# Perceiver layer on one NeuronCore: the value products of cross-attention in blocks of two row tiles, every second step, with a third probability buffer

## The chip, the cores and the metric

The kernel runs on one core of one Trainium2 chip. The metric is the device time of one execution in microseconds. Three runs of the kernel before gave 2969.97 us in the median (2969.86 to 2970.24). All durations below are from one further execution that the hardware profiler recorded; it took 2970.29 us, of which 2968.5 us lie between its first and last instruction (the span).

## The reference

The layer has three residual parts: cross-attention of 512 tokens against a context of 8192 rows, causal self-attention, and a gated feed-forward network on int32 codes. The change touches only the cross-attention:

```
q = x @ Wq.T ; k, v = context @ Wk.T, context @ Wv.T      # 32 heads of 32
q, k = rmsnorm(q), rmsnorm(k)                             # per head
scores = einsum('bhnd,bhmd->bhnm', q, k) * 32 ** -0.5
out = einsum('bhnm,bhmd->bhnd', softmax(scores), v)
x = x + out
```

The softmax is computed without subtracting a maximum: the kernel sums the exponentials and divides at the end.

## The kernel before

**Tiling.** The context is cut into 32 chunks of 256 rows. The 32 heads are done in two passes of 16 heads, so there are 64 *stages*, each one chunk of one pass. A stage has 8 *steps* u = 0..7: four groups g of four heads (`QUAD`), times two row tiles t of 128 context rows (`group_of(u)` gives g, t = u // 2, u % 2).

**What TensorE does in a step** (`stage` under `block.tensor`, in program order):

- the *scores block* (L1381): 12 matmuls 32*128 by 512, four heads side by side on four row strips, three split-precision terms. It waits until ScalarE has finished all four exponentials of the step before, since these read the same four PSUM banks;
- the *value block* of the step before (`times_values`, L1285): probabilities times values, four matmuls 128*32 by 512 in float32, four heads side by side on four column strips. The profile counts each as two passes (x8);
- in step 1 the *squares block* (`sums`, L1260), which adds up the squared keys of the next chunk; in step 2 two transposes (`turn_sums`, L1268) of the result;
- the *projection block* (L1231): in steps 0 to 3 twelve matmuls 128*128 by 512 for the values of the next chunk, in steps 4 to 7 twenty-four by 256 for the keys of the chunk after that.

**ScalarE** (`stage` under `block.scalar`) computes four exponentials of 128x512 in each step (L971) into `probs[u % 2]`, once the scores block is done. Around them it copies keys (L865, step 0 and 6, ahead of the exponentials), values (L855, step 2 and 4, ahead), squares keys (L871, step 0 and 6, behind) and rounds context to fp16 (L849, step 4 and 5, behind).

**VectorE** (`stage` under `block.vector`) adds each step's probabilities to the running denominators (L1200, one 128x2048 add a step), adds a group's finished value product to `att` (`add_outs`, L1159, at the head of every even step), and has the key norms (`key_norms`, a chain of small operations from L1066 on, step 2) and the low halves of keys (L1053) and context (L1023, step 5 and 6).

**Order.** Every engine's order is written out by hand. Stages 0, 1 and the last four of each pass are written out with constants; the 26 between them run in a loop over two stages, where the semaphore counts that are waited for are computed in registers. `pv_done` counts value blocks, `probs_ready` exponentials, `probs_summed` the adds, `scores_ready` the scores blocks. In the last stage of each pass and the first two groups of the next, the denominators are summed by a block of the same form as the value block (`denominators`, L1297: four matmuls 128*32 by 512 in float32, x8), copied, transposed and inverted.

The last stage's projections are absent (there is no next chunk), and so are those of steps 4 to 7 of the stage before it. After the last step come self-attention and the feed-forward network, untouched by the change.

Of the kernel before, what the change touches and what calls it, by code (L numbers as in the profile page):

```python
# [31 lines left out]
def build_perceiver(nc, x, ctx_t, wq_t, wkv_t, wqkv_t, wproj_t, wg_t, wu_t, wd_t, s_gate, s_up, s_down, out):  # L32
# [20 lines left out]
    with ExitStack() as stack:  # L53
# [29 lines left out]
        rs_key = [region(141.25 + 0.125 * b, 0.125).rearrange("p (t h) -> p t h", h=HP) for b in range(2)]  # L83
        probs = [region(142 + 8 * b, 8).rearrange("p (j n) -> p j n", n=N) for b in range(2)]
        prob_sum = region(172, 32)
# [52 lines left out]
        ps = stack.enter_context(nc.psum_tensor("ps", [P, 8, 512], F32))  # L138
        SCORES, OUTS, WORK = 0, 4, 6

# [128 lines left out]
        def group_of(u):  # L270

            return divmod(u, MT)
# [132 lines left out]
        def self_attention_and_ffn_pool(pool):  # L405
            pool.wait_ge(pv_done, STAGES * STEPS)
            pool.wait_ge(probs_summed, STAGES * STEPS)
# [426 lines left out]
        def _(act):  # L834
# [118 lines left out]
            def stage(s, b, p):  # L953
                for u in range(STEPS):
# [3 lines left out]
                    if u in (2, 4) and there(s, 1):  # L958
                        at_least(act, pv_done, s * STEPS)
                        value_copy(s + 1, 1 - b, u // 2 - 1)  # L960
# [5 lines left out]
                    act.wait_ge(scores_ready, n + 1)  # L966
                    at_least(act, pv_done, n - 1)
                    at_least(act, probs_summed, n - 1)
                    for j in range(QUAD):
                        head = QUAD * g + j  # L970
                        nc.scalar.activation(probs[u % 2][:, j], ps[:, SCORES + j, :], ACT.Exp,  # L971
                                             scale=rs_key[b][:, t, head:head + 1]).then_inc(probs_ready, 1)
# [8 lines left out]
                    if u == 6 and there(s, 2):  # L981
                        key_square(s + 2, b, 0)
                    if u in (4, 5) and there(s, 3):
                        ctx_hi(s + 3, 1 - b, u - 4)

# [7 lines left out]
        def _(dve):  # L993
# [158 lines left out]
            def add_outs(count, p, g, bank, first):  # L1152

                at_least(dve, pv_done, count * MT + MT)
                at_least(dve, outs_added, count)
                if first:
                    ins = nc.vector.tensor_copy(att[:, p * GP + g], ps[:, bank, :])
                else:
                    ins = nc.vector.tensor_tensor(att[:, p * GP + g], ps[:, bank, :], att[:, p * GP + g], ALU.add)  # L1159
                ins.then_inc(outs_added, 1)  # L1160
# [9 lines left out]
            def stage(s, b, p):  # L1170
# [3 lines left out]
                for u in range(STEPS):  # L1174
# [8 lines left out]
                    if u == 0 and there(s, 1):  # L1183
                        key_low(s + 1, 1 - b, 1)
                    if u == 1 and there(s, 1):
                        sums_copy(s + 1, 1 - b)
                    if u == 2 and there(s, 1):
                        key_norms(s + 1, 1 - b)
                    if u in (5, 6) and there(s, 3):
                        ctx_lo(s + 3, 1 - b, u - 5)  # L1190
                    if u == 7 and there(s, 2):
                        key_low(s + 2, b, 0)
                    dve.wait_ge(probs_ready, QUAD * n + QUAD)
                    acc = prob_sum[:, QUAD * g * N:QUAD * (g + 1) * N]
                    p_flat = probs[u % 2].rearrange("p j n -> p (j n)")
                    if first and t == 0:
# [17 lines left out]
        def _(pe):  # L1214
# [56 lines left out]

            def times_values(s, b, u, divided=0):

                g, t = group_of(u)
                count = s * GP + g
                if u < MT:
                    pe.wait_ge(value_out, s * MT + (t + 1))
                if t == 0:
                    at_least(pe, outs_added, count - 1)  # L1280
                    if divided:
                        pe.wait_ge(den_inverted, divided)
                for j in range(QUAD):
                    head = QUAD * g + j
                    last = nc.tensor.matmul(ps[32 * j:32 * j + 32, OUTS + g % 2, :],  # L1285
                                            values[b][:, t, head * DH1:(head + 1) * DH1], probs[u % 2][:, j],
                                            start=(t == 0), stop=(t == MT - 1))
                last.then_inc(pv_done, 1)
# [82 lines left out]
            def stage(s, b, p):  # L1371
                for u in range(STEPS):
# [11 lines left out]
                    last.then_inc(scores_ready, 1)  # L1384
                    if u >= 1:
                        g0 = (u - 1) // MT
                        divided = p * GP + g0 - 1 if last_of_pass(s) and g0 >= 2 or first_of_pass(s) and p and g0 < 2 else 0
                        times_values(s, b, u - 1, divided)
                    elif not (p == 0 and first_of_pass(s)):
                        times_values(s - 1, 1 - b, STEPS - 1)  # L1390
                    if due := denominators_due(s, u, p):
                        denominators(*due)
                    if u == 1 and there(s, 1):
                        sums(s + 1, 1 - b)
                    if u == 2 and there(s, 1):
                        turn_sums(s + 1, 1 - b)
# [17 lines left out]
            pe.wait_ge(probs_ready, QUAD * STAGES * STEPS)  # L1414
            times_values(STAGES - 1, 1, STEPS - 1)
            for g in (GP - 2, GP - 1):
# [54 lines left out]
```

## Time and profile before

| | us |
|---|---|
| median of three runs | 2969.97 |
| profiled execution | 2970.29 |
| its span | 2968.5 |
| TensorE busy | 2915.4 |
| VectorE busy | 2052.8 |
| ScalarE busy | 1838.2 |
| first scores block to last | 94.72 to 2415.19 |

A busy TensorE counts a matmul from its start to its modelled end, and matmuls overlap, so its share says only that there is always one in flight. How long a block really takes is read from the starts: from the start of one block to the start of the next.

### The profile page before, as it was taken

To read this page: it belongs to the slowest core of one execution; us is meant where nothing else is said; L and a number is where in the kernel's file an instruction comes from. 1 tells how busy PE (TensorE), PEld (TensorE's weight loads), DVE (VectorE), ACT (ScalarE), POOL (GpSimd) and SP (SyncE) were. 2 spreads that over 40 slices of the span, in tenths; PEclk is the share of its full clock that TensorE was granted. 3 is DMA by queue.
4 is the path that set the end of the run, shared out by engine and by line. 5 is a ranking of instruction groups with operands and counts; after the bars stand their busy time and mean duration, and the time that the engine had idled before them with its cause. 6 is when DMAs were issued, how large, how long until landed. Compare 5 with 4: busy or idle time off the path is not lost. (4 is left out here: it accounts for less than half of the span.)

```text
span 2968.5 us, 56800 instructions
## 1 busy us (share of the span) xinstructions
PE 2915.4 (98%) x22849; PEld 1363.0 (46%) x22849; DVE 2052.8 (69%) x2534; ACT 1838.2 (62%) x3012; POOL 27.8 (1%) x38
## 2 busy tenths in 40 slices
PE   8999999999999999999999999999999969999999
PEld 4544444444444444444444444444444424444444
DVE  7677777777777777777777777777777674456641
ACT  5666666666666666676666666666666644443640
POOL 0000000000000000000000000000000000000110
PEclk9999999999999999999999999999999989999999
DMA  4200000000000000121000000000000004001640
GB/s 182 88 30 29 28 28 28 28 28 28 28 28 32 36 31 29 44 69 61 28 28 28 28 28 28 28 28 28 28 28 28 15 8 150 36 1 58 234 149 30
DMA packets 29565, 139.21 MB, mean 47 GB/s; under 512 B 3488, under 2 KB 3488, under 8 KB 21280
## 3 DMA queue, kind: packets, MB, share of 16 engines
q1 hardware_dynamic: 29472, 137.92, 13.4%
q8 instruction: 64, 1.05, 0.2%
q14 instruction: 29, 0.24, 0.0%
HBM read 135.81 MB, written 2.10 MB: 46 GB/s over the span
## 5 line engine op out<-in xcount | busy, mean ns | idle before, releaser
L1231 PE MATMUL ps<-arena 128*128 128x256 f16 (+1 forms) x11072 | 1825.9, 320 | 8.1 <-DVE arena L1041 4.5
L971 ACT ACTIVATE arena<-ps,arena 128x512 f32<-128x512 f32 x2048 | 1239.5, 688 | 460.9 <-PE ps L1381 448.3
L1231 PEld LDWEIGHTS ps<-arena 128*128 128x128 f16 x11072 | 1042.5, 98 | 934.9 <-issue 362.3
L1200 DVE TENSOR_TENSOR arena<-arena 128x2048 f32<-128x2048 f32 x504 | 1154.0, 2290 | 301.7 <-ACT arena L971 301.7
L1285 PE MATMUL ps<-arena 128*32 128x512 f32 x4096 | 546.4, 605 | 2.3 <-DVE rden L1166 1.4
L1381 PE MATMUL ps<-arena 32*128 32x512 f16 x6144 | 423.4, 378 | 12.3 <-ACT arena L971 12.3
L1159 DVE TENSOR_TENSOR arena<-ps,arena 128x512 f32<-128x512 f32 x248 | 171.3, 691 | 196.8 <-PE ps L1285 196.7
L1381 PEld LDWEIGHTS ps<-arena 32*128 32x128 f16 x6144 | 112.8, 92 | 238.9 <-issue 158.8
L855 ACT ACTIVATE arena<-ps 128x512 f32<-128x512 f32 x128 | 76.4, 597 | 185.2 <-PE ps L1231 185.2
L1285 PEld LDWEIGHTS ps<-arena 128*32 128x32 f32 x4096 | 80.7, 108 | 220.3 <-issue 191.9
L1023 DVE SCALAR_TENSOR_TENSOR arena<-arena 128x1024 f16<-128x1024 f32 x128 | 155.5, 1217 | 7.2 <-ACT arena L849 7.2
L1053 DVE SCALAR_TENSOR_TENSOR arena<-ps,arena 128x512 f16<-128x512 f32 x128 | 87.9, 687 | 92.8 <-ACT arena L871 92.8
L865 ACT ACTIVATE arena<-ps 128x512 f16<-128x512 f32 x128 | 76.5, 597 | 107.1 <-PE ps L1231 107.1
L849 ACT ACTIVATE arena<-arena 128x1024 f16<-128x1024 f32 x128 | 136.8, 1072 | 0.0
L1018 DVE SCALAR_TENSOR_TENSOR arena<-arena 128x1024 f16<-128x1024 f32 x56 | 67.1, 1219 | 44.3 <-ACT arena L838 44.1
L468 ACT ACTIVATE arena<-arena 128x1024 f16<-128x1024 int32 x66 | 65.4, 1048 | 47.0 <-PE ps L1231 46.8
L447 ACT ACTIVATE arena<-ps,arena 128x128 f32<-128x128 f32 (+1 forms) x64 | 33.8, 527 | 74.3 <-DVE arena L539 72.5
L871 ACT ACTIVATE arena<-ps 128x512 f32<-128x512 f32 x128 | 78.6, 614 | 0.0
L557 DVE TENSOR_REDUCE code_max<-arena 128x1 f32<-128x1024 int32 x66 | 76.8, 1209 | 0.0
L537 DVE CUSTOM_DVE_ANT_0 ps<-ps,arena 128x128 f32<-128x128 f32 (+1 forms) x64 | 31.9, 498 | 59.7 <-PE ps L668 59.6
L838 ACT ACTIVATE arena<-arena 128x1024 f16<-128x1024 f32 x56 | 57.7, 1061 | 9.3 <-DMA arena<-in_wq_t 7.7
L573 DVE SCALAR_TENSOR_TENSOR arena<-ps,su,arena 128x512 f32<-128x512 f32 x22 | 16.5, 751 | 67.2 <-PE ps L1231 64.0
(95 smaller groups left out, 901.2 us busy)
## 6 DMA issues: line engine op xcount, KB each, us to landing
arena<-in_ctx_t SPq DMA_DIRECT2D x64, 1024.0 KB, 4.8
arena<-in_wqkv_t SPq DMA_DIRECT2D x24, 512.0 KB, 3.7
arena<-in_wg_t SPq DMA_DIRECT2D x22, 512.0 KB, 3.5
arena<-in_wu_t SPq DMA_DIRECT2D x22, 512.0 KB, 4.7
arena<-in_wd_t SPq DMA_DIRECT2D x22, 512.0 KB, 4.9
arena<-in_wkv_t SPq DMA_DIRECT2D x16, 512.0 KB, 12.3
arena<-in_wq_t SPq DMA_DIRECT2D x8, 512.0 KB, 9.7
arena<-in_wproj_t SPq DMA_DIRECT2D x8, 512.0 KB, 3.5
```

The lines of the kernel that those rows point to most:

```text
L557: nc.vector.tensor_reduce(code_max[:, n:n + 1], w_stage[n % 4].bitcast(I32), AX_X, ALU.max, apply_absolute_value=True).then_inc(codes_chec ...
L849: nc.scalar.activation(ctx_hl[b][0][:, 4 * half:4 * half + 4], ctx_f[:, 4 * half:4 * half + 4], ACT.Copy, scale=ACT_SCALE).then_inc(ctx_hi ...
L865: nc.scalar.activation(kT[b][0][:, 2 * half:2 * half + 2], key_bank(half, b), ACT.Copy, scale=KEY_SCALE / PROD).then_inc(key_hi, 1)
L871: nc.scalar.activation(keys_sq[:, 2 * half:2 * half + 2], key_bank(half, b), ACT.Square, scale=1.0 / PROD).then_inc(key_squared, 1)
L971: nc.scalar.activation(probs[u % 2][:, j], ps[:, SCORES + j, :], ACT.Exp, scale=rs_key[b][:, t, head:head + 1]).then_inc(probs_ready, 1)
L1023: nc.vector.scalar_tensor_tensor(ctx_hl[b][1][at], ctx_f[at], ACT_SCALE, ctx_hl[b][0][at], ALU.mult, ALU.subtract).then_inc(ctx_split, 1)
L1053: nc.vector.scalar_tensor_tensor(lo, bank, KEY_SCALE / PROD, hi, ALU.mult, ALU.subtract).then_inc(key_lo, 1)
L1159: ins = nc.vector.tensor_tensor(att[:, p * GP + g], ps[:, bank, :], att[:, p * GP + g], ALU.add)
L1200: ins = nc.vector.tensor_tensor(acc, acc, p_flat, ALU.add)
L1231: return nc.tensor.matmul(dst, left[a](d), right[b_](d), start=(i == 0), stop=last_item)
L1285: last = nc.tensor.matmul(ps[32 * j:32 * j + 32, OUTS + g % 2, :], values[b][:, t, head * DH1:(head + 1) * DH1], probs[u % 2][:, j], start ...
L1381: last = nc.tensor.matmul(ps[:, SCORES + j, :], kT[b][a][rows, g, t * P:(t + 1) * P], qT[c][rows, p * GP + g, :], start=(k == 0), stop=(k ...
```

## The change

The value products of a group's two row tiles are issued as one block of eight matmuls (x16 in the profile's count) in every even step: behind the scores block of step 2, 4 and 6 for groups 0, 1 and 2, and behind that of step 0 of the next stage for group 3. Odd steps have no value block. The squares block moves from step 1 to step 2, the two transposes from step 2 to step 3, and on VectorE the copy and the norms that go with them likewise. The probabilities of a step now live longer, so there are three buffers of 8 KB, taken in the order `PROBS_AT`. `pv_done` counts groups. The second half of the context rounding moves from step 5 to step 6 on ScalarE and from step 6 to step 7 on VectorE.

```
-        probs = [region(142 + 8 * b, 8).rearrange("p (j n) -> p j n", n=N) for b in range(2)]
+        probs = [region(142 + 8 * b, 8).rearrange("p (j n) -> p j n", n=N) for b in range(3)]
...
+        PROBS_AT = (0, 1, 2, 0, 1, 0, 2, 1)
...
# ScalarE
-                        at_least(act, pv_done, s * STEPS)
+                        at_least(act, pv_done, s * GP)
                         value_copy(s + 1, 1 - b, u // 2 - 1)
...
                     act.wait_ge(scores_ready, n + 1)
-                    at_least(act, pv_done, n - 1)
+                    at_least(act, pv_done, s * GP + (u + 1) // 2 - 1)
                     at_least(act, probs_summed, n - 1)
...
-                        nc.scalar.activation(probs[u % 2][:, j], ps[:, SCORES + j, :], ACT.Exp,
+                        nc.scalar.activation(probs[PROBS_AT[u]][:, j], ps[:, SCORES + j, :], ACT.Exp,
...
-                    if u in (4, 5) and there(s, 3):
-                        ctx_hi(s + 3, 1 - b, u - 4)
+                    if u in (4, 6) and there(s, 3):
+                        ctx_hi(s + 3, 1 - b, u // 2 - 2)
...
# VectorE
-                at_least(dve, pv_done, count * MT + MT)
+                dve.wait_ge(pv_done, count + 1)
...
-                    if u == 1 and there(s, 1):
+                    if u == 2 and there(s, 1):
                         sums_copy(s + 1, 1 - b)
-                    if u == 2 and there(s, 1):
+                    if u == 3 and there(s, 1):
                         key_norms(s + 1, 1 - b)
-                    if u in (5, 6) and there(s, 3):
-                        ctx_lo(s + 3, 1 - b, u - 5)
+                    if u in (5, 7) and there(s, 3):
+                        ctx_lo(s + 3, 1 - b, u // 2 - 2)
...
# TensorE
-            def times_values(s, b, u, divided=0):
-                g, t = group_of(u)
+            def times_values(s, b, g, divided=0):
                 count = s * GP + g
-                if u < MT:
-                    pe.wait_ge(value_out, s * MT + (t + 1))
-                if t == 0:
-                    at_least(pe, outs_added, count - 1)
-                    if divided:
-                        pe.wait_ge(den_inverted, divided)
-                for j in range(QUAD):
-                    head = QUAD * g + j
-                    last = nc.tensor.matmul(ps[32 * j:32 * j + 32, OUTS + g % 2, :],
-                                            values[b][:, t, head * DH1:(head + 1) * DH1], probs[u % 2][:, j],
-                                            start=(t == 0), stop=(t == MT - 1))
+                if g == 0:
+                    pe.wait_ge(value_out, s * MT + MT)
+                at_least(pe, outs_added, count - 1)
+                if divided:
+                    pe.wait_ge(den_inverted, divided)
+                for t in range(MT):
+                    for j in range(QUAD):
+                        head = QUAD * g + j
+                        last = nc.tensor.matmul(ps[32 * j:32 * j + 32, OUTS + g % 2, :],
+                                                values[b][:, t, head * DH1:(head + 1) * DH1],
+                                                probs[PROBS_AT[MT * g + t]][:, j], start=(t == 0), stop=(t == MT - 1))
                 last.then_inc(pv_done, 1)
...
-                    if u >= 1:
-                        g0 = (u - 1) // MT
+                    if u % 2 == 0 and u >= 2:
+                        g0 = u // 2 - 1
...
-                        times_values(s, b, u - 1, divided)
-                    elif not (p == 0 and first_of_pass(s)):
-                        times_values(s - 1, 1 - b, STEPS - 1)
+                        times_values(s, b, g0, divided)
+                    elif u == 0 and not (p == 0 and first_of_pass(s)):
+                        times_values(s - 1, 1 - b, GP - 1, (p - 1) * GP + GP - 2 if first_of_pass(s) else 0)
...
-                    if u == 1 and there(s, 1):
+                    if u == 2 and there(s, 1):
                         sums(s + 1, 1 - b)
-                    if u == 2 and there(s, 1):
+                    if u == 3 and there(s, 1):
                         turn_sums(s + 1, 1 - b)
```

**TensorE, first stage of the loop's body, step 1.** L1381 is the scores block, L1285 the value block, L1260 the squares, L1231 the projections; L280 are register computations. Before:

```order
L1381 MATMUL ps<-arena 128x512 [waits probs_ready]
L1381 MATMUL ps<-arena 128x512 x11
L280 ISA [waits value_out]
L1285 MATMUL ps<-arena 32x512 [waits outs_added]
L1285 MATMUL ps<-arena 32x512 x3
L1260 MATMUL ps<-arena 32x256 [waits key_lo]
L1260 MATMUL ps<-arena 32x256 x3
L1231 MATMUL ps<-arena 128x512 x12
```

The same place in the changed kernel (steps 1 and 2; lines are up to one apart: L1380 scores, L1284 values, L1261 squares, L1232 projections):

```order
L1380 MATMUL ps<-arena 128x512 [waits probs_ready]
L1380 MATMUL ps<-arena 128x512 x11
L1232 MATMUL ps<-arena 128x512 x12
L281 ISA
L1380 MATMUL ps<-arena 128x512 [waits probs_ready]
L1380 MATMUL ps<-arena 128x512 x11
L1277 REGISTER_ALU
L281 ISA [waits value_out]
L1284 MATMUL ps<-arena 32x512 [waits outs_added]
L1284 MATMUL ps<-arena 32x512 x7
L1261 MATMUL ps<-arena 32x256 [waits key_lo]
L1261 MATMUL ps<-arena 32x256 x3
```

Step 1 has lost its value and squares blocks; step 2 has the value block twice as long, with the squares block behind it.

**ScalarE, first stage of the loop's body, steps 4 and 5.** L971 are the exponentials, L848 and L849 the context rounding, L966 and L280 registers. Before:

```order
L966 REGISTER_ALU
L971 ACTIVATE arena<-ps,arena 128x512 [waits probs_summed,pv_done,scores_ready]
L971 ACTIVATE arena<-ps,arena 128x512 x3
L848 ISA
L849 ACTIVATE arena<-arena 128x1024 [waits ctx_loaded]
L966 REGISTER_ALU
L971 ACTIVATE arena<-ps,arena 128x512 [waits probs_summed,pv_done,scores_ready]
L971 ACTIVATE arena<-ps,arena 128x512 x3
L849 ACTIVATE arena<-arena 128x1024 [waits ctx_loaded]
```

In the changed kernel (L972 exponentials, L850 rounding):

```order
L967 REGISTER_ALU
L972 ACTIVATE arena<-ps,arena 128x512 [waits probs_summed,pv_done,scores_ready]
L972 ACTIVATE arena<-ps,arena 128x512 x3
L849 ISA
L850 ACTIVATE arena<-arena 128x1024 [waits ctx_loaded]
L967 REGISTER_ALU
L281 REGISTER_ALU [waits scores_ready]
L972 ACTIVATE arena<-ps,arena 128x512 [waits probs_summed,pv_done]
L972 ACTIVATE arena<-ps,arena 128x512 x3
```

In step 5 a second register computation stands between the wait for the scores and the first exponential; steps 3 and 7 have the same, in both stages of the loop's body, and the even steps and step 1 do not change in this respect. The rounding behind step 5 has gone to step 6. The kernel before has such a row only in step 0, where the changed kernel has it too:

```order
L966 ISA [waits key_rs_ready]
L280 REGISTER_ALU [waits scores_ready]
L971 ACTIVATE arena<-ps,arena 128x512 [waits probs_summed,pv_done]
L971 ACTIVATE arena<-ps,arena 128x512 x3
L871 ACTIVATE arena<-ps 128x512 [waits sums_ready]
```

There the register row follows the wait for the scores, as it now does in steps 3, 5 and 7.

## Rows read from the trace of the kernel before

**Rows 1.** The page, busy time of each engine: us, share of the span, instructions.
```profile
PE 2915.4 (98%) x22849; PEld 1363.0 (46%) x22849; DVE 2052.8 (69%) x2534; ACT 1838.2 (62%) x3012; POOL 27.8 (1%) x38
```

**Rows 2.** Windows: us, busy of PE, PEld, DVE, ACT, POOL; PEclk; DMA share, GB/s.
```profile
130.14:1261.65 1131.51, 1131.51 (x9761) 527.33 (x9761) 837.40 (x876) 767.61 (x1246) 0.00 (x0) 1.00 0.09 31
...
1004.14:1040.55 36.41, 36.41 (x315) 16.97 (x315) 26.83 (x29) 24.62 (x40) 0.00 (x0) 1.00 0.08 29
```

**Rows 3.** Timeline of TensorE, stage 25: start, us, engine, line, operation.
```profile
1004.14 0.83 PE L1381 MATMUL ps<-arena 32*128 32x512 f16 x12
1004.89 1.06 PE L1285 MATMUL ps<-arena 128*32 128x512 f32 x8
1005.89 2.76 PE L1231 MATMUL ps<-arena 128*128 128x512 f16 x12
1008.59 0.83 PE L1381 MATMUL ps<-arena 32*128 32x512 f16 x12
...
1013.47 0.83 PE L1381 MATMUL ps<-arena 32*128 32x512 f16 x12
...
1018.18 0.83 PE L1381 MATMUL ps<-arena 32*128 32x512 f16 x12
...
1022.63 0.82 PE L1381 MATMUL ps<-arena 32*128 32x512 f16 x12
...
1027.11 0.82 PE L1381 MATMUL ps<-arena 32*128 32x512 f16 x12
```

**Rows 4.** Timeline of TensorE, the first step of stage 0 and the next start.
```profile
94.72 0.83 PE L1381 MATMUL ps<-arena 32*128 32x512 f16 x12
...
95.65 2.42 ACT L971 ACTIVATE arena<-ps,arena 128x512 f32<-128x512 f32 x4 [0.24 <-PE ps L1381]
...
98.17 0.82 PE L1381 MATMUL ps<-arena 32*128 32x512 f16 x12
```

**Rows 5.** Timeline of TensorE, stage 31, step 4: a denominators block behind a value block.
```profile
1241.89 1.06 PE L1285 MATMUL ps<-arena 128*32 128x512 f32 x8
1242.77 1.04 PE L1297 MATMUL ps<-arena,ones 128*32 128x512 f32 x8
1243.74 0.50 PE L1231 MATMUL ps<-arena 128*128 128x256 f16 x3
```

**Rows 6.** Timeline, stage 25, step 1: weight loads of the squares inside the value block.
```profile
1009.34 1.07 PE L1285 MATMUL ps<-arena 128*32 128x512 f32 x8
...
1009.80 0.13 PEld L1260 LDWEIGHTS ps<-arena 128*32 128x32 f32 x4 [0.30 <-issue]
1010.22 0.61 PE L1260 MATMUL ps<-arena 128*32 128x256 f32 x8
```

**Rows 7.** Timeline of ScalarE, stage 25: exponentials of steps 0, 1; context rounding.
```profile
1005.15 2.42 ACT L971 ACTIVATE arena<-ps,arena 128x512 f32<-128x512 f32 x4 [0.31 <-PE ps L1381]
...
1009.47 2.42 ACT L971 ACTIVATE arena<-ps,arena 128x512 f32<-128x512 f32 x4 [1.41 <-PE ps L1381]
...
1030.29 1.07 ACT L849 ACTIVATE arena<-arena 128x1024 f16<-128x1024 f32 x1
```

**Rows 8.** Timeline of stage 63, where no projections are left.
```profile
2395.62 0.83 PE L1381 MATMUL ps<-arena 32*128 32x512 f16 x12 [1.53 <-ACT arena L971]
...
2396.50 2.42 ACT L971 ACTIVATE arena<-ps,arena 128x512 f32<-128x512 f32 x4 [0.94 <-PE ps L1381]
...
2398.97 0.83 PE L1381 MATMUL ps<-arena 32*128 32x512 f16 x12 [1.53 <-ACT arena L971]
```

**Rows 9.** Timeline of VectorE, stage 25: probability add, group add.
```profile
1008.70 2.28 DVE L1200 TENSOR_TENSOR arena<-arena 128x2048 f32<-128x2048 f32 x1
...
1024.52 0.69 DVE L1159 TENSOR_TENSOR arena<-ps,arena 128x512 f32<-128x512 f32 x1 [0.72 <-PE ps L1285]
```

**Rows 10.** Timeline of stage 63: a value block behind a wait; exponentials of step 6.
```profile
2408.27 1.82 PE L1285 MATMUL ps<-arena 128*32 128x512 f32 x8 [0.68 <-DVE rden L1166]
...
2411.64 0.69 ACT L971 ACTIVATE arena<-ps,arena 128x512 f32<-128x512 f32 x1 [1.58 <-PE ps L1381]
```

More of the change, by code:

```diff
@@ L405, in self_attention_and_ffn_pool @@
         def self_attention_and_ffn_pool(pool):
-            pool.wait_ge(pv_done, STAGES * STEPS)
+            pool.wait_ge(pv_done, STAGES * GP)
             pool.wait_ge(probs_summed, STAGES * STEPS)
@@ L1194, in stage @@
                     acc = prob_sum[:, QUAD * g * N:QUAD * (g + 1) * N]
-                    p_flat = probs[u % 2].rearrange("p j n -> p (j n)")
+                    p_flat = probs[PROBS_AT[u]].rearrange("p j n -> p (j n)")
                     if first and t == 0:
@@ L1414, in _ @@
             pe.wait_ge(probs_ready, QUAD * STAGES * STEPS)
-            times_values(STAGES - 1, 1, STEPS - 1)
+            times_values(STAGES - 1, 1, GP - 1, PASSES * GP - 2)
             for g in (GP - 2, GP - 1):
```

## The prediction

> **What bounds the kernel now.** I read the page's busy shares first, then the windows, then the timeline of one stage. The busy shares name TensorE, with 98% against 69% for VectorE and 62% for ScalarE [rows 1]. In a long stretch of full stages, 1 to 31, TensorE is busy for every microsecond, 1131.51 of 1131.51, at a granted clock of 1.00, its higher level of 2.4 GHz, while VectorE has work for 74% and ScalarE for 68% [rows 2]. So what counts there is the sum of TensorE's blocks. One stage takes 36.41 us [rows 2]; the starts of the scores blocks cut it into steps of 4.45, 4.88, 4.71 and 4.45 us with value projections and 4.48 us, four times, with key projections [rows 3].
>
> The other limit lies just below. In stage 63, without projections, TensorE waits for the exponentials: they start 0.88 us behind the scores block, run for 2.42 and the next scores block starts 0.05 after their end, so that a step takes 3.35 us [rows 8]. No step can be shorter. In the full stages the same chain needs 0.88 + 2.42 = 3.30 us of a step of 4.45 and hides [rows 3, 7]. The change brings every second step close to it.
>
> **What the new blocks cost on TensorE.** A value block costs what lies between its start and the start of the projections behind it: 1.00 us [rows 3]. The first step of stage 0 has none, and goes straight from scores to projections: it takes 3.45 us instead of 4.45 [rows 3, 4], so removing the block gives its whole 1.00 back and the change from one form of block to the other costs no more. What two value blocks in a row cost, the trace shows almost literally: in stage 31 a denominators block of the same form (128*32 by 512, float32, x8) stands behind a value block, and both take 1243.74 - 1241.89 = 1.85 us [rows 5]. Two separate ones cost 2.00. The saving for a pair is 0.15 by these rows and 0.13 if I allow for the rounding of each; I take 0.14, that is 0.56 a stage.
>
> The squares block and the two transposes keep their cost (0.43 and 0.26 us, from 4.88 and 4.71 against 4.45) and only change step [rows 3]. Expected steps on TensorE: 5.30, 3.45, 5.73, 3.71, 5.33, 3.48, 5.33, 3.48, together 35.8 to 35.9 (36.41 - 0.56 = 35.85).
>
> **What the odd steps then wait for.** In step 1 the exponentials end 3.30 us behind the start of the scores, 0.15 before TensorE wants the banks. Rows 4 show such a case: end at 95.65 + 2.42 = 98.07, next scores at 98.17, step 3.45: 0.10 of lead costs nothing. Step 3 carries the transposes and has 0.4 of lead. Steps 5 and 7 would have 0.18, but in the 52 looped stages the order has put a register computation between the wait for the scores and the first exponential. Step 0 has this already in the kernel before: there the exponentials start 1.01 behind the scores instead of 0.88 [rows 3, 7], so the price is 0.13. Steps 5 and 7 then end their exponentials at 1.01 + 2.42 = 3.43, and the next scores can start at 3.48: exactly what TensorE needs itself. Step 5 loses nothing. Behind step 7 TensorE too has a register computation between the wait for the exponentials and the first scores matmul; until now that hid in 1.1 us of lead. The profile has no row for it on TensorE. It is bounded by 0 and by the 0.13 that ScalarE pays for the like; I take 0.10, nearer to the row. That is 52 x 0.10 = 5 us lost, and up to 0.5 for step 5.
>
> **What stays hidden.** The even steps take 5.3 us or more, and their exponentials, even behind a key or value copy of 0.6, are through at 3.4 to 3.5. Behind those of step 6 now stand the square (0.6) and the second context rounding (1.07) [rows 7], 5.1 in all, before step 7 starts at 5.33. VectorE has 26.8 us of work in 35.9. Its group add (0.69) [rows 9] starts when the long value block is through, at about 2.85 of an even step, and the probability add (2.28) behind it [rows 9] ends at about 5.8. The exponentials two steps later, which need it, start at 5.33 + 3.48 + 0.88 = 9.7. If this cover of almost 4 us were gone, each late microsecond would count. The norms (2.6 us together) run at the start of step 3 and the context low half (1.22) and key low half in step 7, when VectorE would otherwise wait for exponentials until 3.3. The third buffer keeps the exponentials of an odd step clear of the long block: the block that they wait for was issued a step before. On the DMA queue the next context load is released about a step later than before and has some 20 us until it is read; SP's order is otherwise the same. Behind the final exponentials eight matmuls run instead of four, +0.85, but VectorE's last probability add takes 2.3 at the same time and its result is needed first: I count 0, at most 0.9.
>
> **The sum.** Groups whose value block lies in a step bound by TensorE: four in each of stages 0 to 61 and the first of stage 62, 249. 249 x 0.14 = 34.9. One block of 1.00 goes from such a step to one that waits for exponentials (stage 62, step 3 to 4). In stage 63 the value block of step 5 waits 0.68 for an inverse, and the exponentials of step 6 start 0.6 late behind it [rows 10]; that value block now comes a step later: 0.6. Gain 36.5, loss 5.2 + 0.3 = 5.5; net 31.0. 2970.29 - 31.0 = 2939.3. The profiled execution is 0.3 above the median of the runs, which makes 2939.0.
>
> **The rivals.**
> - *The late registers cost nothing* (TensorE's hides, or the exponentials start at 0.88 all the same). For it: both are hundredths against a lead of 0.05 to 0.18. Against it: step 0. 2939.0 - 5.5 = 2933.5.
> - *The odd steps want more lead.* If steps 5 and 7 need 0.1 more each, because TensorE has nothing queued when the scores come free, that is 52 x 0.2 = 10.4 more, 2949.4. For it: rows 4 are one case, in a stage with constants.
> - *The second row tile costs as much as the first*, as the rule on weight loads has it. Then only 1.6 us is gained and 5.5 lost: 2973.9. By the page's sentence the same figure follows. The loads inside the value block speak against it.
> - *Slower: ScalarE paces the odd steps.* With an extra delay d of the exponentials in steps 1, 3, 5 and 7, TensorE waits d less the lead beyond 0.05 (0.10, 0.37, 0.13, 0.13). At d = 0.32 the waits, 0.55 us a stage, eat the saving; only beyond that is it a loss. At d = 0.5 they are 1.27 us a stage: 52 x 1.27 = 66, less 36.5 gained, 2999.5. It would need register and semaphore rows four times as dear as in step 0.
>
> **How the numbers follow.** Forecast as worked out, 2936 to 2944: 0.58. Late registers for nothing: 0.14. More lead wanted: 0.17. No gain from the pair: 0.07. Slower: 0.04. A measurement of this kernel can tell about 0.2% from no change, 5.9 us: the first three cases are faster (0.89), the fourth is the same, the fifth slower. The range goes from a little under the second case, for a pair saving of 0.15, to a little over the third, 2931 to 2952.
>
> **What would show it.** Starts of scores blocks in a looped stage: 5.3, 3.45, 5.7, 3.7, 5.3, 3.5, 5.3, 3.6, and a stage of about 35.95. A value block of x16 that lasts 1.85 from its start to the projections. Exponentials 1.01 behind the scores in looped steps 3, 5 and 7, 0.88 in the stages with constants. TensorE waiting for L972 before looped step 0 and nowhere else in full stages. The prediction is wrong if an odd step takes over 3.6, if the x16 block takes near 2.0, if VectorE or the context loads appear among the waits of full stages, or if the granted clock in them falls under 1.00.

## The result and the profile after

The changed kernel takes 2945.12 us in the median of four runs (2941.61 to 2946.0), the kernel before 2969.91 beside it: a ratio of 0.9915, with a 95% interval of 0.9898 to 0.9932. That is faster, by 25 us where 31 were forecast (2939), and inside the range. The profiled execution took 2944.86 us, its span 2943.1.

The page's shares have hardly moved. What has moved is ScalarE's idle time: ahead of the exponentials it is 650 us (461 before), ahead of the key and value copies 76 (292 before). The odd steps are now hardly longer than their exponentials, so the copies behind them start almost at once, and the exponentials of the odd steps follow a long step. Busy line, and then from the costliest groups (busy us, mean ns, idle before):

```profile
PE 2889.4 (98%) x22849; PEld 1389.8 (47%) x22849; DVE 2045.3 (69%) x2534; ACT 1836.1 (62%) x3012; POOL 27.9 (1%) x38
...
L972 ACT ACTIVATE arena<-ps,arena 128x512 f32<-128x512 f32 x2048 | 1239.6, 689 | 649.7 <-PE ps L1380 638.9
```

Timeline of TensorE and ScalarE in stage 25, the one of [rows 3] and [rows 7] (start, us, engine, line):

```profile
991.28 0.83 PE L1380 MATMUL ps<-arena 32*128 32x512 f16 x12
992.03 1.92 PE L1284 MATMUL ps<-arena 128*32 128x512 f32 x16
992.31 2.42 ACT L972 ACTIVATE arena<-ps,arena 128x512 f32<-128x512 f32 x4 [0.41 <-PE ps L1380]
993.89 2.76 PE L1232 MATMUL ps<-arena 128*128 128x512 f16 x12
...
996.59 0.83 PE L1380 MATMUL ps<-arena 32*128 32x512 f16 x12
...
997.47 2.42 ACT L972 ACTIVATE arena<-ps,arena 128x512 f32<-128x512 f32 x4 [2.25 <-PE ps L1380]
...
1000.04 0.83 PE L1380 MATMUL ps<-arena 32*128 32x512 f16 x12
...
1005.78 0.83 PE L1380 MATMUL ps<-arena 32*128 32x512 f16 x12
...
1009.50 0.83 PE L1380 MATMUL ps<-arena 32*128 32x512 f16 x12
...
1014.84 0.83 PE L1380 MATMUL ps<-arena 32*128 32x512 f16 x12
...
1015.85 2.42 ACT L972 ACTIVATE arena<-ps,arena 128x512 f32<-128x512 f32 x4 [2.11 <-PE ps L1380]
...
1018.33 0.83 PE L1380 MATMUL ps<-arena 32*128 32x512 f16 x12
...
1023.67 0.83 PE L1380 MATMUL ps<-arena 32*128 32x512 f16 x12
...
1024.68 2.42 ACT L972 ACTIVATE arena<-ps,arena 128x512 f32<-128x512 f32 x4 [1.62 <-PE ps L1380]
...
1027.23 0.83 PE L1380 MATMUL ps<-arena 32*128 32x512 f16 x12
```

The scores blocks cut the stage into 5.31, 3.45, 5.74, 3.72, 5.34, 3.49, 5.34 and 3.56 us. The long value block takes 993.89 - 992.03 = 1.86 us to the projections. The exponentials start 0.88 behind the scores in step 1 (996.59 to 997.47), but 1.01 in step 5 (1014.84 to 1015.85) and in step 7 (1023.67 to 1024.68).

I call *middle* what lies between the first scores block and that of stage 62, step 4, and *end* what lies between that one and the last scores block. Windows (us, busy of PE, PEld, DVE, ACT, POOL; PEclk; DMA) of stage 25, of the end (the window is 0.2 us wider) and of the middle:

```profile
991.28:1027.23 35.95, 35.94 (x314) 17.39 (x315) 26.72 (x29) 24.61 (x40) 0.00 (x0) 1.00 0.08 28
2343.90:2389.10 45.20, 30.44 (x258) 7.34 (x256) 30.77 (x20) 28.42 (x47) 0.00 (x0) 0.81 0.00 1
94.51:2344.06 2249.55, 2249.14 (x19639) 1086.75 (x19638) 1673.58 (x1772) 1549.46 (x2517) 0.00 (x0) 1.00 0.09 32
```

and the end in the kernel before:

```profile
2375.40:2415.20 39.80, 24.60 (x249) 5.66 (x249) 29.20 (x19) 28.19 (x47) 0.00 (x0) 0.96 0.00 1
```

So the account is this. The middle went from 2280.7 us (94.72 to 2375.44) to 2249.6: 31.2 less. The end went from 39.8 to 45.0: 5.3 more, at a granted clock of 0.81 where it was 0.96. What lies outside the two took 0.5 more. 31.2 - 5.3 - 0.5 = 25.4, the difference of the spans.

The end is where the forecast missed. Timeline of stage 62, steps 5 to 7, of the changed kernel, and the window of step 6:

```profile
2347.42 0.83 PE L1380 MATMUL ps<-arena 32*128 32x512 f16 x12 [0.68 <-ACT arena L972]
...
2350.77 1.47 PE L1380 MATMUL ps<-arena 32*128 32x512 f16 x12 [2.53 <-ACT arena L972]
2352.17 3.64 PE L1284 MATMUL ps<-arena 128*32 128x512 f32 x16
...
2355.75 1.09 PE L1380 MATMUL ps<-arena 32*128 32x512 f16 x12
```

```profile
2350.77:2355.75 4.98, 4.98 (x30) 0.91 (x31) 2.27 (x1) 2.42 (x4) 0.00 (x0) 0.50 0.00 0
```

With no projections left, TensorE runs a scores block of 0.83 in step 5 and then waits 2.53 us. The scores block behind that wait takes 1.47 and the long value block 3.64, almost twice its 1.92: the granted clock is 0.50 there, the lower of its two levels, 1.2 GHz. 1.4 + 3.6 is more than the 3.35 us that the exponentials ask for, so the step takes 4.98. The end has five such waits, and the long blocks behind them take 3.64, 3.24, 2.70, 1.92 and 3.38 us: the clock fell behind most of them, not behind all.

### The profile page after: what moved, and what is told of

The parts are those of the page before. It is cut to its first block, busy times and chain, and to the rows that moved or that the text cites. A ratio compares the mean times of both kernels' runs of the same rounds, so it can differ in the third digit from the quotient of the medians.

```text
span 2943.1 us, 56930 instructions
## 1 busy us (share of the span) xinstructions
PE 2889.4 (98%) x22849; PEld 1389.8 (47%) x22849; DVE 2045.3 (69%) x2534; ACT 1836.1 (62%) x3012; POOL 27.9 (1%) x38
## 4 chain that ended last, share of the span: by engine, by line
PE 97%; DVE 2%; ACT 1%; issue 0%; DMA 0%; ACTq 0%; DVEq 0%
PE ps L1232 60%; PE ps L1284 16%; PE ps L1380 13%; PE ps L669 1%; PE ps L1318 1%; PE ps L690 1%; PE ps L1261 1%; PE ps L1269 1%; PE ps L680 0%; ACT arena L972 0%; PE ps L1224 0%; PE ps L1296 0%; DVE bn L1030 0%; DVE arena L515 0%; DVE ps L514 0%
## 5 line engine op out<-in xcount | busy, mean ns | idle before, releaser
L1232 PE MATMUL ps<-arena 128*128 128x256 f16 (+1 forms) x11072 | 1826.7, 320 | 8.1 <-DVE arena L1042 4.5
L972 ACT ACTIVATE arena<-ps,arena 128x512 f32<-128x512 f32 x2048 | 1239.6, 689 | 649.7 <-PE ps L1380 638.9
L1232 PEld LDWEIGHTS ps<-arena 128*128 128x128 f16 x11072 | 1041.1, 98 | 859.4 <-issue 285.4
L1284 PE MATMUL ps<-arena 128*32 128x512 f32 x4096 | 497.8, 604 | 2.5 <-ACT arena L972 2.5
L1380 PE MATMUL ps<-arena 32*128 32x512 f16 x6144 | 425.1, 379 | 13.7 <-ACT arena L972 13.3
L1284 PEld LDWEIGHTS ps<-arena 128*32 128x32 f32 x4096 | 107.7, 110 | 267.8 <-issue 261.8
L1380 PEld LDWEIGHTS ps<-arena 32*128 32x128 f16 x6144 | 114.5, 93 | 241.2 <-issue 96.1
L850 ACT ACTIVATE arena<-arena 128x1024 f16<-128x1024 f32 x128 | 137.7, 1078 | 0.0
L839 ACT ACTIVATE arena<-arena 128x1024 f16<-128x1024 f32 x56 | 57.8, 1061 | 10.5 <-DMA arena<-in_wq_t 8.7
```

The source lines that it names most:

```text
L850: nc.scalar.activation(ctx_hl[b][0][:, 4 * half:4 * half + 4], ctx_f[:, 4 * half:4 * half + 4], ACT.Copy, scale=ACT_SCALE).then_inc(ctx_hi ...
L972: nc.scalar.activation(probs[PROBS_AT[u]][:, j], ps[:, SCORES + j, :], ACT.Exp, scale=rs_key[b][:, t, head:head + 1]).then_inc(probs_ready, 1)
L1232: return nc.tensor.matmul(dst, left[a](d), right[b_](d), start=(i == 0), stop=last_item)
L1380: last = nc.tensor.matmul(ps[:, SCORES + j, :], kT[b][a][rows, g, t * P:(t + 1) * P], qT[c][rows, p * GP + g, :], start=(k == 0), stop=(k ...
```

## Experiments

Every run is compared with the kernel before in the same session; its median over all sessions is 2969.8. Middle and end are each read from the run's own profiled execution. The changed kernel has 2249.6 and 45.0.

**The late registers.**

```
-                    act.wait_ge(scores_ready, n + 1)
                     at_least(act, pv_done, s * GP + (u + 1) // 2 - 1)
                     at_least(act, probs_summed, n - 1)
+                    act.wait_ge(scores_ready, n + 1)
```

> The changed kernel, with ScalarE's waits in another order: the register that the wait for value blocks needs is computed ahead of the wait for the scores, not behind it. Theory (late registers): the exponentials of looped steps 3, 5 and 7 start 0.88 behind the scores instead of 1.01, and looped step 7 takes 3.49 instead of 3.56. That is 0.075 x 50 steps = 3.7 us, so about 2941.4 against the 2945.1 of the changed kernel, with the same losses in the last twelve steps. Rival (the 0.075 is TensorE's own register computation, whatever ScalarE does): step 7 stays at 3.56 and the time at 2945.

Measured: 2941.07 us (2937.95 to 2944.83). Window of its middle:

```profile
94.46:2339.95 2245.49, 2245.49 (x19639) 1086.47 (x19639) 1674.23 (x1772) 1551.21 (x2517) 0.00 (x0) 1.00 0.09 33
```

The middle is 4.1 us shorter, and TensorE is busy for every hundredth of it. Timeline around a looped step 7:

```profile
1021.76 0.83 PE L1380 MATMUL ps<-arena 32*128 32x512 f16 x12
1022.63 2.42 ACT L972 ACTIVATE arena<-ps,arena 128x512 f32<-128x512 f32 x4 [1.48 <-PE ps L1380]
1025.24 0.83 PE L1380 MATMUL ps<-arena 32*128 32x512 f16 x12
```

0.88 from scores to exponentials again, and a step of 3.48. The theory holds, and the rival is out. The medians too are 4.1 apart, but the runs of the two kernels overlap; it is the middle that decides. In the stages written with constants the same edit moved the wait for the scores out of the first exponential into an instruction before it, and there the exponentials start at 0.96 instead of 0.88. That cost nothing in the middle and lengthened the steps of the end to 3.44; the end took 46.5 in this execution.

**Keeping TensorE at work at the end.**

```
+                    if u % 2 and isinstance(s, int) and (s == STAGES - 1 or s == STAGES - 2 and u >= 4):
+                        pe.wait_ge(value_out, STAGES * MT)
+                        pe.wait_ge(sums_taken, STAGES)
+                        for k in range(9):
+                            nc.tensor.matmul(ps[:, WORK, :], kT[b][0][:, 0, 0:P], qT[0][:, 0, :], start=True, stop=True)
```

> The changed kernel, with nine matmuls 128*128 by 512 into an unused PSUM bank in each odd step from stage 62, step 5 on, where TensorE otherwise waits 2.5 us for exponentials; their output is not read. In the changed kernel the stretch from stage 62, step 4 to the last scores block takes 45.0 us, against 39.8 before. Theory (clock): the long waits let the granted clock fall to half, and a value block of eight matmuls then takes 3.64 us; with the filler the clock stays at 1.00 and the stretch takes 39 to 40 us, so the kernel 5 to 6 us less, about 2939.5. Rival (the long value block and the denominators' waits are the loss in themselves): the stretch stays at 45 and the kernel at 2945 or above, since the filler adds work.

Measured: 2939.71 us (2939.1 to 2940.19). Window of its end, and two steps there:

```profile
2343.90:2383.90 40.00, 33.42 (x302) 10.31 (x305) 30.44 (x20) 28.42 (x47) 0.00 (x0) 1.00 0.01 1
```

```profile
2347.30 0.83 PE L1380 MATMUL ps<-arena 32*128 32x512 f16 x12 [0.68 <-ACT arena L972]
2348.06 2.12 PE L1396 MATMUL ps<-arena 128*128 128x512 f16 x9
...
2350.65 0.83 PE L1380 MATMUL ps<-arena 32*128 32x512 f16 x12 [0.48 <-ACT arena L972]
2351.41 1.92 PE L1284 MATMUL ps<-arena 128*32 128x512 f32 x16
...
2354.01 0.83 PE L1380 MATMUL ps<-arena 32*128 32x512 f16 x12 [0.67 <-ACT arena L972]
```

More work took less time: the wait of 2.53 has become 0.48, the clock stays at 1.00, the long block takes 1.92 and the steps 3.35. Nothing else was changed, so 5.1 us of the loss at the end (45.0 to 39.9) are the clock. Where the exponentials pace the step, the long block alone costs nothing.

**One row tile a step at the end.**

```
+                    single = isinstance(s, int) and (s == STAGES - 1 or s == STAGES - 2 and u > 4)
+                    if single:
+                        if u % 2:
+                            times_values(s, b, u // 2, p * GP + u // 2 - 1 if last_of_pass(s) and u // 2 >= 2 else 0, (0,))
+                        elif u:
+                            times_values(s, b, u // 2 - 1, 0, (1,))
...
```

> The changed kernel, but from stage 62, step 5 on the value block of each row tile is issued alone in its own step as in the kernel before, so that TensorE's waits are 1.5 us in every step instead of 2.5 in every second. Theory (clock): the clock falls once or not at all in the stretch, as before; the stretch takes 39.5 to 40.5 and the kernel about 2940. The rival (the long block is the loss in itself, clock or not) gives about the same time here, and tells itself apart only in the run with the filler; if both stay at 2945, neither holds.

Measured: 2937.8 us (2937.78 to 2937.95), 7.3 less than the changed kernel and the steadiest of all. Its end:

```profile
2344.40:2383.60 39.20, 23.93 (x257) 5.85 (x260) 30.01 (x19) 28.23 (x47) 0.00 (x0) 1.00 0.00 1
```

TensorE is busy for only 23.9 of 39.2 us here, less than in the changed kernel (30.4 of 45.2), and yet the clock stays up: its waits are 1.5 us in every step instead of 2.5 in every second. It beats the filler by 0.8 in the end, because in the two steps with denominators a block of four, not eight, stands before them (4.43 against 4.84). The other 1.4 us of the 7.3 lie outside middle and end, in one block behind them (the last paragraphs of the next section).

The same run answers a question that the forecast left behind. In stage 63 a value block waits for an inverse here too, as in [rows 10]:

```profile
2377.28 1.06 PE L1285 MATMUL ps<-arena 128*32 128x512 f32 x8 [0.69 <-DVE rden L1167]
```

It takes 1.06 where rows 10 have 1.82, and the step behind it takes 4.43 where the kernel before has 5.07. The mean granted clock there (2408.20 to 2411.60) is 0.54 in the kernel before; in this run it is 1.00. So those 0.6 us of the kernel before were the clock and not the wait.

**The two tiles apart.** A *change of form* is a place where blocks of another tile shape follow: scores are 32*128, values and squares 128*32, projections 128*128. Here the second tile's matmuls stand behind half of the projections, except in steps with denominators, with `tiles` as an argument of `times_values`:

```
+                            value_items(s + 1, 1 - b, pass_of(s, 1, p), u // 2, 0, 6)
+                            second()
+                            value_items(s + 1, 1 - b, pass_of(s, 1, p), u // 2, 6, 12)
...
+                            key_items(s + 2, b, pass_of(s, 2, p), u - 4, 0, 12)
+                            second()
+                            key_items(s + 2, b, pass_of(s, 2, p), u - 4, 12, 24)
```

> The changed kernel, with the second row tile's four value matmuls moved behind the first half of the projections of the same step, except in steps with denominators. Same matmuls, same steps, same waits, but two more changes of form (projections to values and back) per pair. Theory (a change of form costs): the second tile's matmuls cost 1.0 to 1.1 us instead of 0.86, so an even step takes 5.5 to 5.6 instead of 5.34 and the kernel is slower by 0.14 to 0.25 us for each of 244 pairs: 2979 to 3005. Rival (the gain of the changed kernel comes from fewer, longer waits or from the buffers, not from the blocks being in a row): even steps stay at 5.34, and the time near 2945.

Measured: 3004.54 us (ratio 1.0119, 1.0099 to 1.0139), slower than before. Timeline of a step:

```profile
1006.23 0.83 PE L1382 MATMUL ps<-arena 32*128 32x512 f16 x12
1006.99 1.06 PE L1285 MATMUL ps<-arena 128*32 128x512 f32 x8
1007.99 1.48 PE L1232 MATMUL ps<-arena 128*128 128x256 f16 x12
1009.40 1.07 PE L1285 MATMUL ps<-arena 128*32 128x512 f32 x8
1010.40 1.48 PE L1232 MATMUL ps<-arena 128*128 128x256 f16 x12
1011.82 0.83 PE L1382 MATMUL ps<-arena 32*128 32x512 f16 x12
```

Each value block takes its 1.00 again, the projections cut in two take 1.41 and 1.42 instead of 2.72 in one, and the step 5.58 or 5.59 instead of 5.34: 0.24 more for two more changes of form, 0.12 each. The kernel before had one change per pair more than the changed kernel, this one has two more than the changed one. Its middle is 59.9 us longer than that of the changed kernel, with the same buffers and the same waits, and TensorE is busy throughout in both. So the gain in the middle is the missing change of form, and no wait or buffer has a part in it.

**The squares back in step 1.**

```
-                    if u == 2 and there(s, 1):
+                    if u == 1 and there(s, 1):
                         sums(s + 1, 1 - b)
-                    if u == 3 and there(s, 1):
+                    if u == 2 and there(s, 1):
                         turn_sums(s + 1, 1 - b)
```

and likewise VectorE's copy and norms.

> The changed kernel, with the squares block back in step 1 (behind the scores block, where no value block stands now), the two transposes back in step 2, and VectorE's copy and norms back with them. Theory (a change of form costs): behind a value block the squares block costs 0.43, but between scores and projections it brings a form of its own and costs 0.12 to 0.14 more, so a stage takes 36.05 to 36.1 instead of 35.95, 63 of them 8 to 9 us, the kernel about 2953.5. Rival (only the exponentials' lead matters): step 1 has more work then and step 2 less, the stage stays at 35.95 and the time at 2945.

Measured: 2955.64 us (2955.13 to 2956.37). Timeline of step 1:

```profile
1001.24 0.83 PE L1380 MATMUL ps<-arena 32*128 32x512 f16 x12
1001.99 0.64 PE L1261 MATMUL ps<-arena 128*32 128x256 f32 x8
1002.56 2.76 PE L1232 MATMUL ps<-arena 128*128 128x512 f16 x12
1005.26 0.82 PE L1380 MATMUL ps<-arena 32*128 32x512 f16 x12
```

The squares block adds 0.57 to its step (4.02 for 3.45), where behind a value block it added 0.43 (5.74 for 5.31): 0.14 more, once a stage. The middle is 10.9 longer, where 8 to 9 were expected; most of the rest is step 3, which without the transposes is as short as step 5 and now feels its late registers too (3.49, not 3.46, in the looped stages). So without moving the squares the change would have gained 14 of its 25 us.

**Two buffers.**

```
-        probs = [region(142 + 8 * b, 8).rearrange("p (j n) -> p j n", n=N) for b in range(3)]
+        probs = [region(142 + 8 * b, 8).rearrange("p (j n) -> p j n", n=N) for b in range(2)]
...
-        PROBS_AT = (0, 1, 2, 0, 1, 0, 2, 1)
+        PROBS_AT = (0, 1, 0, 1, 0, 1, 0, 1)
...
-                    at_least(act, pv_done, s * GP + (u + 1) // 2 - 1)
+                    at_least(act, pv_done, s * GP + u // 2)
```

> The changed kernel with two probability buffers, u % 2, so that the exponentials of an even step have to wait for the value block of that same step. Theory (what the third buffer is worth): they start about 2.75 behind the scores instead of 0.88 and end at 5.17, just ahead of the 5.28 at which TensorE would begin to wait, so steps 0, 2 and 4 stay at 5.3 to 5.7; but in step 6 the square and the context rounding behind them end only at 6.85, the exponentials of step 7 start 0.5 late, and step 7 takes 3.95 to 4.05 instead of 3.56. A stage is 0.4 to 0.55 longer, the kernel 2970 to 2980. Rival (the buffer is not needed): 2945. Rival (every even step waits): 0.1 to 0.3 more in each, beyond 2985.

Measured: 2972.66 us (ratio 1.0012), as expected in sum, but not in its parts. Timeline of steps 6 and 7:

```profile
1024.84 2.42 ACT L972 ACTIVATE arena<-ps,arena 128x512 f32<-128x512 f32 x4 [2.05 <-PE ps L1284]
1027.13 0.61 ACT L872 ACTIVATE arena<-ps 128x512 f32<-128x512 f32 x1
1027.43 0.83 PE L1380 MATMUL ps<-arena 32*128 32x512 f16 x12
1027.61 1.08 ACT L850 ACTIVATE arena<-arena 128x1024 f16<-128x1024 f32 x1
1028.56 2.45 ACT L972 ACTIVATE arena<-ps,arena 128x512 f32<-128x512 f32 x4
...
1031.13 0.83 PE L1380 MATMUL ps<-arena 32*128 32x512 f16 x12
```

The exponentials of even steps start 2.75 behind the scores, as expected, and those of step 7 at 1.13 instead of the 1.5 that I had added up: on ScalarE each operation starts 0.13 us before the one ahead of it is recorded as ended (1027.13 + 0.61 is 1027.74, the next starts at 1027.61), so sums of durations count too much. Step 7 takes 3.70, a stage 0.15 more; the middle costs only 9.3. The larger part, 17.1, is the end (62.1 us): there the exponentials have to wait for long value blocks at the lower clock, at a mean of 0.70.

```profile
2353.50:2415.60 62.10, 35.03 (x257) 7.69 (x258) 30.90 (x21) 28.19 (x47) 0.00 (x0) 0.70 0.00 1
```

**The context rounding back.**

```
-                    if u in (4, 6) and there(s, 3):
-                        ctx_hi(s + 3, 1 - b, u // 2 - 2)
+                    if u in (4, 5) and there(s, 3):
+                        ctx_hi(s + 3, 1 - b, u - 4)
```

and likewise `ctx_lo` in steps 5 and 6.

> The changed kernel, with the second half of the context rounding back where it was: step 5 on ScalarE, step 6 on VectorE. Theory: ScalarE has room in either place; behind step 5 the rounding ends at 4.5, and the exponentials of step 6 start up to 0.7 late in a step that has 2.0 of lead, so that all step lengths stay within 0.02 us and the time is 2945 give or take 2. Rival (the move is needed for the short odd steps): step 6 or 7 grows by 0.1 or more, 2951 and up.

Measured: 2945.44 us (2944.28 to 2946.59); the middle is 2249.8, against 2249.6. No step length moved by 0.02, though the exponentials of step 6 start 1.24 behind the scores instead of 0.88. This part of the change is worth nothing with three buffers.

**The two savings together.** `c_split_end`'s edit, and in looped stages alone:

```
+                    if isinstance(s, int):
+                        act.wait_ge(scores_ready, n + 1)
                     at_least(act, pv_done, s * GP + (u + 1) // 2 - 1)
                     at_least(act, probs_summed, n - 1)
+                    if not isinstance(s, int):
+                        act.wait_ge(scores_ready, n + 1)
```

> The changed kernel with two of the runs before put together: in the looped stages ScalarE waits for the value blocks and sums ahead of the scores, so that no register computation stands between scores and exponentials (stages with constants keep the order of the changed kernel, since there the other order made the exponentials start at 0.96 instead of 0.88), and at the end each row tile's value block stands in its own step. Theory: both savings add up, 4.0 from the middle and 7.3 from the end: about 2934. Rival (the end's saving was the phase of the clock and not the split): the time scatters between 2934 and 2942.

Measured: 2934.64 us (2933.6 to 2934.74), a ratio of 0.9882 (0.9866 to 0.9899) to the kernel before. Its middle and its end:

```profile
94.47:2339.89 2245.42, 2245.42 (x19641) 1086.57 (x19641) 1673.59 (x1772) 1551.24 (x2517) 0.00 (x0) 1.00 0.09 33
2339.90:2379.00 39.10, 23.83 (x253) 5.78 (x252) 29.92 (x19) 28.23 (x47) 0.00 (x0) 1.00 0.01 1
```

The savings add up, and the runs do not scatter: this version beats the changed kernel by 10.5 us and the one before by 35. It differs from `c_split_end` by the order of the waits alone; against that run its middle is 4.4 us shorter and its median 3.2, and here the runs do not overlap.

## Why the prediction was right, and what it missed

The time lies inside the range, but not inside the 2936 to 2944 of the case that was forecast: at 2945.12 it lies between that case and "More lead wanted" (2949.4). The range reaches so far up for the sake of that rival, which did not come; what lengthened the kernel was something that the prediction had not priced. In the middle the mechanism was right; that the time as a whole fell inside is partly luck.

*The bound.* TensorE's blocks in a row, with the exponentials' 3.35 us just below: right. The odd steps come to 3.45 to 3.72 and TensorE is busy for 2249.14 of 2249.55.

*The pair.* 1.85 was read from the denominators block behind a value block [rows 5]; the long block takes 1.86. The cause, a change of form, is shown: two more of them cost 0.24 a pair, one more for the squares 0.14. What a change of form does inside TensorE is not shown. The sentence of the Trainium skill's "TensorE: Matmul & The Clock Gate", under "What overlaps and what doesn't", on weight loads and row groups does not hold for these blocks; the pair costs 1.86, not 2.00. The passage on a background weight buffer stands ahead of that list, and not later as the prediction says.

*The squares and the transposes.* That they keep their cost and only change step is right to 0.01 (5.74 and 3.72 for 5.73 and 3.71). It hides that this held only because the squares stayed behind a value block: left in step 1, they would have cost 0.14 more.

*The late registers.* Right in place and kind: exponentials at 1.01, step 5 at 3.49, TensorE waiting behind looped step 7. There the next scores block starts 0.13 behind the end of the exponentials (1024.68 + 2.42 = 1027.10, then 1027.23), where rows 8 show 0.05. The size of TensorE's own part was 0.10 by an estimate between 0 and 0.13; step 7 shows 3.56 for 3.48 or 3.49, so 0.075. Step 5, with exponentials just as late, does not show it, nor does step 7 in the stages with constants (3.48). That fits the register computation ahead of looped step 0, but no run takes that one out. The loss in the middle was put at 5.5; moving ScalarE's registers gave back 4.1. With 34.9 + 1.0 - 5.5 the prediction had 30.4 for the middle, where 31.2 was measured: the loss was 1.4 too large and the saving by pairs 0.6 too large (a full stage with constants goes from 36.42 to 35.87, 0.55 and not 0.56), and the two errors partly cancel.

*What stays hidden.* Neither VectorE nor the context loads nor ScalarE in step 6 appear in any step length, and moving the rounding back changed nothing. Nor do the eight matmuls behind the final exponentials: the transposes that follow start 7.37 us behind the last scores block in both kernels. The third buffer was said to keep "the exponentials of an odd step clear of the long block"; without it those of the even steps wait, and in the middle it is worth 9.3 us.

*The end.* This is the step that failed. The prediction counted the end at 0.6 gained: "that value block now comes a step later". It put the late exponentials of [rows 10] down to the wait for the inverse. The same rows show the value block at 1.82 us, where others take 1.06, and `c_split_end` shows that the 0.6 was the lower clock. So the prediction did not ask what the change does to TensorE's waits, and to its clock, where no projections fill them. The waits went from 1.5 us in every step [rows 8] to 2.5 in every second; the clock fell again and again, and a block of eight matmuls at the lower clock no longer fits beside the exponentials. The end came out at 45.03 where 39.75 - 0.6 = 39.15 was forecast, 5.9 more; with it right the forecast would have been 2945. The filler and the split part the two causes: with nine matmuls in each wait the end is 5.1 us shorter, which is the clock, and with the value blocks split it is 5.9 shorter. The 0.8 between them are the long blocks ahead of the denominators.

*The rivals.* None of them came. "More lead wanted" comes near the measured time with 2949.4, but step 5 lost nothing with 0.05 of lead, and what step 7 lost was already in the forecast. In "Slower", the waits at d = 0.32 add up to 0.22 + 0.19 + 0.19 = 0.60 us a stage and not 0.55, so that the saving is eaten at d = 0.31.

What stays open: outside middle and end the spans of these runs differ by up to 2.5 us, with nothing changed in the program there but the last value blocks. Between the changed kernel and four others (the one before, `a_waits_first`, the filler, the split one), the difference there lies mostly in one block of 24 projections, behind a wait of 2.96 us and some 26.3 us behind the last scores block. In the kernel before, and in the changed one:

```profile
2441.44 7.57 PE L1231 MATMUL ps<-arena 128*128 128x512 f16 x24 [2.96 <-DVE arena L1041]
2415.34 8.21 PE L1232 MATMUL ps<-arena 128*128 128x512 f16 x24 [2.96 <-DVE arena L1042]
```

In the split kernel the same block takes 6.81. It starts at a granted clock of 0.50 in all three, and how long that lasts differs. So this part of each difference, 0.6 us against the changed kernel and 1.4 for the split one, is no merit or fault of the edits. The changed kernel's runs spread over 4.4 us while the split one's agree to 0.2. That fits a clock that falls at another moment in each run, but only one execution of each was profiled.

## What to carry to other kernels

On TensorE, a change from one tile shape to another costs time: each further one cost 0.12 to 0.14 us here, between values and projections and around the squares alike. Count the changes per loop and put blocks of one form in a row. Before believing a saving that makes one step short and the next long, look at the stretches where no filler work is left: there the same reordering can gather the waits into longer ones, behind which the clock fell to half here. And where counts live in registers, put the wait that comes last behind the others, so that nothing is computed after it; where they are constants, that order cost 0.08 us here.

## What the runs showed of the hardware

- The granted clock did not go by how busy TensorE was. At 24 busy us of 39, with waits of 1.5 us in every step, it stayed at 1.00; at 30 of 45, with waits of 2.5 in every second step, its mean was 0.81. The pattern of the waits does not settle it alone: the kernel before, with waits of 1.5 us like those of the split one, fell once, behind a wait of 0.68 us in stage 63 (mean 0.96).
- Nine matmuls into an unused bank in each such wait made the kernel 5 us faster, with a clock of 1.00 in the end.
- A register computation between a wait and the instruction that it frees costs 0.13 us on ScalarE (with the second semaphore's row). On TensorE 0.075 us show where one stands, but no run took it out.
- In stages with constants, which of three waits an exponential carries itself is worth 0.08 us.
